# Splitting the 128-token block of a linear-attention kernel in two halves of 64 tokens

**Profile.** How to read it: one execution, slowest core, us unless ns; L and a number is a source line. 1 busy time by engine, 2 the same in 40 slices (tenths; PEclk the granted TensorE clock), 3 DMA queues, 4 the chain that set the end, 5 groups by cost and what they waited for, 6 DMA issues and landing times.

```text
span 380.6 us, 15255 instructions
## 1 busy us (share of the span) xinstructions
PE 341.6 (90%) x5677; PEld 301.2 (79%) x5678; DVE 242.7 (64%) x889; ACT 218.4 (57%) x513; POOL 129.7 (34%) x199
## 2 busy tenths in 40 slices
PE   4999999999999999999999999997517999999960
PEld 3778889897988989799798978986404999989960
DVE  3756476676757667676766767667683556666751
ACT  4876665665656566565755666551005777766620
POOL 2633122231323213132231323225436655434553
PEclk9999999999999999999999999999958999999996
DMA  6998000100100010010000000000000110000000
GB/s 220 339 340 331 4 9 2 32 18 2 30 2 14 0 28 16 0 28 0 14 14 14 14 0 14 3 15 17 13 16 28 37 37 16 22 14 16 22 22 14
DMA packets 11668, 16.88 MB, mean 44 GB/s; under 512 B 1488, under 2 KB 7792, under 8 KB 11120
## 3 DMA queue, kind: packets, MB, share of 16 engines
q1 hardware_dynamic: 10096, 13.22, 10.6%
q0 software_dynamic: 1536, 3.17, 2.6%
HBM read 10.05 MB, written 6.33 MB: 43 GB/s over the span
## 4 chain that ended last, share of the span: by engine, by line
PE 82%; DVE 5%; issue 4%; POOL 3%; ACT 2%; DMA 2%; DVEq 1%; POOLq 0%; SPq 0%; ACTq 0%
PE ps_p L1098 25%; PE ps_m L1210 8%; PE ps_p L1331 7%; PE ps_o L1341 7%; PE ps_s L1135 7%; PE ps_o L1172 5%; PE ps_m L1190 5%; PE ps_o L1155 4%; PE ps_t L1147 4%; PE ps_t L1204 4%; PE ps_o L1157 3%; POOL rows_all L561 1%; PE ps_o L1159 1%; DMA out_dram<-y,idx_to 1%; PE ps_t L1092 1%
## 5 line engine op out<-in xcount | busy, mean ns | idle before, releaser
L470 POOL TENSOR_TENSOR og<-num,rden 128x512 f32<-128x512 f32 x32 | 33.9, 1060 | 162.7 <-DVE num L767 162.7
L743 DVE SCALAR_TENSOR_TENSOR qk<-expo,relu 128x512 f32<-128x512 f32 x64 | 43.3, 693 | 19.0 <-ACT relu L582 19.0
L581 ACT ACTIVATE expo<-ps_p 128x512 f32<-128x512 f32 x64 | 38.4, 600 | 21.2 <-PE ps_p L1098 19.3
L613 ACT ACTIVATE probs_far<-ps_s 64x256 f32<-64x256 f32 x64 | 22.0, 376 | 49.4 <-DVE probs L751 49.4
L751 DVE TENSOR_TENSOR probs<-ps_s,causal 128x256 f32<-128x256 f32 x64 | 24.2, 419 | 34.1 <-PE ps_s L1135 29.9
L1157 PE MATMUL ps_o<-v,probs_far 64*64 64x65 f32 x512 | 44.9, 224 | 0.0
L1159 PE MATMUL ps_o<-v,probs 64*64 64x65 f32 x512 | 44.9, 224 | 0.0
L1098 PE MATMUL ps_p<-xt_hi,w_hi 128*128 128x256 f32 x128 | 40.2, 314 | 3.3 <-DVE w_lo L876 2.1
L1331 PE MATMUL ps_p<-xt_all,w_now 128*128 x312 | 41.6, 277 | 1.6 <-ACT expo L700 0.9
L1155 PE MATMUL ps_o<-v,probs 64*64 64x65 f32 x512 | 40.4, 218 | 0.6 <-issue 0.5
L1331 PEld LDWEIGHTS ps_p<-xt_all,w_now 128*128 128x128 f32 x312 | 37.8, 192 | 2.8 <-issue 2.6
(11 more groups left out here) (175 smaller groups left out, 848.1 us busy)
## 6 DMA issues: line engine op xcount, KB each, us to landing
lots<-rows_all SPq DMA_DIRECT2D x4, 1032.0 KB, 11.3
w_tab<-in_L_ffn_W_dram SPq DMA_DIRECT2D x1, 2048.0 KB, 9.6
x_in<-in_L_attn_x_dram SPq DMA_DIRECT2D x8, 128.0 KB, 2.8
w_full<-in_L_attn_w_qkv_dram SPq DMA_DIRECT2D x8, 128.0 KB, 3.0
x_res<-in_L_attn_x_dram SPq DMA_DIRECT2D x16, 64.0 KB, 1.8
w_full<-in_L_attn_w_qkv_dram SPq DMA_DIRECT2D x2, 256.0 KB, 4.3
w_full<-in_L_attn_w_gate_dram SPq DMA_DIRECT2D x2, 256.0 KB, 4.5
wo<-in_L_attn_w_out_dram SPq DMA_DIRECT2D x1, 512.0 KB, 5.8
```

The source lines that it names most:

```text
L470: nc.gpsimd.tensor_tensor(og[:].rearrange("p j h d -> p h j d"), num[:], rden[:].broadcast_to([P, 2, LOT, HD]), ALU.mult).then_inc(og_read ...
L581: nc.scalar.activation(expo[f % 2][:], ps_p[f % 2][:], ACT.Exp)
L743: nc.vector.scalar_tensor_tensor(qk[:, LOT * g + f, :, :, :].rearrange("p a b t -> p (a b t)"), expo[f % 2][:], 1.0, relu[f % 2][:], ALU.m ...
```

**Starting point.**

| | before |
|---|---|
| median of the runs | 382.72 us |
| profiled execution | 382.38 us, span 380.6 us |
| TensorE products busy | 341.6 us (90%) |
| weight loads busy | 301.2 us (79%) |
| VectorE busy | 242.7 us (64%) |
| ScalarE busy | 218.4 us (57%) |
| GpSimd busy | 129.7 us (34%) |
| chain that ended last, TensorE's share | 82% |

**Computes.**

```python
qkv = (x @ w_qkv).reshape(b, t, 3, H, D)          # b=2, t=1024, H=16, D=64
q, k, v = (qkv[:, :, 0], qkv[:, :, 1], qkv[:, :, 2])
gate = jax.nn.sigmoid((x @ w_gate).reshape(b, t, H, D))
q = jax.nn.elu(q) + 1.0
k = jax.nn.elu(k) + 1.0
k_cum = jnp.cumsum(k, axis=1)
kv = jnp.cumsum(k[..., None, :] * v[..., :, None], axis=1)
numerator = jnp.einsum('bthj,bthij->bthi', q, kv)
denominator = jnp.einsum('bthj,bthj->bth', q, k_cum)
out = numerator / (denominator[..., None] + 1e-06) * gate
x = layernorm(x + out.reshape(b, t, H * D) @ w_out)
h = mod(int32(x[:, 0] + x[:, 1]), 8); sel = [h, mod(h + 1, 8)]
for e in range(8):
    acc += (any(sel == e) / 2) * (maximum(x @ W1[e] + b1[e], 0) @ W2[e] + b2[e])
out = layernorm(x + acc)
```

**Patch.** A block of 128 tokens now has two states: one ahead of its first half, and one in the middle (mid). Each half has its own scores and masks; the blocks probs_far and their copy on ScalarE are gone. For the pairs 2 and 3 of each unit the token halves of keys and values are exchanged, so that all products of scores, state, attend and sums use one 64x64 section, spread over the four sections. Transposed x is kept with its first 64 tokens repeated behind the last, and the projections of these keys and values read it from token 64. Keys are transposed and summed a unit ahead; the second half's sums go to the bank of the transpositions. VectorE makes the numerator of the unit before, then both states, and masks the next unit's scores at the end. The last four units also sum keys and values, of their first half alone.

```diff
-        xt_hi = sb("xt_hi", [P, B, P], F32R)
-        xt_lo = sb("xt_lo", [P, B, P], F32R)
+        xt_hi = sb("xt_hi", [P, B, P + HD], F32R)
+        xt_lo = sb("xt_lo", [P, B, P + HD], F32R)
...
-        probs_far = [sb(f"probs_far{b}", [P, 2, LOT, HD]) for b in range(B)]
...
-
-        state = [sb(f"state{b}", [P, PAIRS, VW]) for b in range(B)]
...
+        def states(buffer):
+            flat = buffer[:].rearrange("p t d -> p (t d)")
+            return [flat[:, i * PAIRS * VW:(i + 1) * PAIRS * VW].rearrange("p (a d) -> p a d", d=VW) for i in range(B)]
+
+        state = [[sb(f"state{b}", [P, PAIRS, VW]) for b in range(B)], states(xt_all)]
+        mid = states(acc)
...
+        ps_s2 = ctx.enter_context(nc.psum_tensor("ps_s2", [P, 2, 512], F32))
+        ps_o2 = ctx.enter_context(nc.psum_tensor("ps_o2", [P, 2, 512], F32))
+        ps_s = [ps_s2[:, i, :] for i in range(2)]
+        ps_o = [ps_o2[:, i, :] for i in range(2)]
...
+        SUMMED = 4 * NR - 4
...
-            def far(u, b):
-
-                after(act, pe_o, u - 1)
-                for h in range(2):
-                    act.wait_ge(probs_ready, 2 * u + h + 1)
-                    last = nc.scalar.activation(probs_far[b][0:HD, h, :, :],
-                                                ps_s[h][0:HD, :].rearrange("p (a t) -> p a t", t=P)[:, :, HD:P], ACT.Copy)
-                last.then_inc(far_ready, 1)
...
             def split_x(r):
 
                 dve.wait_ge(pe_xt, r + 1)
-                turned = ps_t[:, 0:B * P].rearrange("p (b t) -> p b t", b=B)
-                nc.vector.tensor_copy(xt_hi[:], turned).then_inc(xt_half, 1)
+                turned = ps_s2[:, :, X_AT:X_AT + P]
+                first = slice(0, HD)
+                nc.vector.tensor_copy(xt_hi[:, :, 0:P], turned)
+                nc.vector.tensor_copy(xt_hi[:, :, P:P + HD], turned[:, :, first]).then_inc(xt_half, 1)
                 dve.wait_ge(xt_half, r + 1)
-                nc.vector.tensor_tensor(xt_lo[:], turned, xt_hi[:].bitcast(F32), ALU.subtract).then_inc(xt_ready, 1)
+                nc.vector.tensor_tensor(xt_lo[:, :, 0:P], turned, xt_hi[:, :, 0:P].bitcast(F32), ALU.subtract)
+                nc.vector.tensor_tensor(xt_lo[:, :, P:P + HD], turned[:, :, first], xt_hi[:, :, P:P + HD].bitcast(F32),
+                                        ALU.subtract).then_inc(xt_ready, 1)
...
 
                 dve.wait_ge(pe_s, u + 1)
                 after(dve, pe_o, u - 1)
-                for h in range(2):
-                    nc.vector.tensor_tensor(probs[b][:, h, :, :], ps_s[h][:].rearrange("p (a t) -> p a t", t=P)[:, :, 0:HD],
-                                            causal2[:].unsqueeze(1).broadcast_to([P, LOT, HD]), ALU.mult).then_inc(probs_ready, 1)
+                nc.vector.tensor_tensor(probs[b][:].rearrange("p h a t -> p h (a t)"), ps_s2[:, :, 0:LOT * HD],
+                                        causal2[:].unsqueeze(1).broadcast_to([P, 2 * LOT, HD]), ALU.mult)\
+                    .then_inc(probs_ready, 1)
 
             def numerator(u, g, b):
-                heads = [ps_o[h][:, 0:LOT * VW].rearrange("p (a d) -> p a d", d=VW) for h in range(2)]
-                gates = gate[b][:, 8 * g:8 * g + 8, :].rearrange("p (a h) d -> p h a d", h=2)
+                heads = ps_o2[:].rearrange("p s (i d) -> p (s i) d", d=P)
 
                 dve.wait_ge(pe_o, u + 1)
                 after(dve, og_ready, u)
-                for h in range(2):
-                    last = nc.vector.tensor_scalar(den[:, h, :, :], heads[h][:, :, HD:VW], 2.0, 2 * DEN_EPS, ALU.mult, ALU.add)
-                last.then_inc(den_ready, 1)
+                nc.vector.tensor_scalar(den[:], heads[:, :, HD:VW], 2.0, 2 * DEN_EPS, ALU.mult, ALU.add).then_inc(den_ready, 1)
                 dve.wait_ge(den_ready, u + 1)
                 nc.vector.reciprocal(rden[:], den[:]).then_inc(rden_ready, 1)
                 dve.wait_ge(gate_ready, u + 1)
-                for h in range(2):
-                    last = nc.vector.scalar_tensor_tensor(num[:, h, :, :], gates[:, h, :, :], 1.0, heads[h][:, :, 0:HD],
-                                                          ALU.add, ALU.mult)
-                last.then_inc(num_ready, 1)
-
-            def add_state(u, g, b, first):
-
+                nc.vector.scalar_tensor_tensor(num[:], gate[b][:, 8 * g:8 * g + 8, :], 1.0, heads[:, :, 0:HD],
+                                               ALU.add, ALU.mult).then_inc(num_ready, 1)
+
+            def add_states(u, r, g, b, first):
+
+                def lot(buffer):
+                    return buffer[:, LOT * g:LOT * g + LOT, :].rearrange("p a d -> p (a d)")
+
+                now, then = state[r % 2][b], state[1 - r % 2][b]
                 dve.wait_ge(pe_kv, u + 1)
-                lot = state[b][:, LOT * g:LOT * g + LOT, :].rearrange("p a d -> p (a d)")
                 if first:
-                    nc.vector.tensor_copy(lot, ps_m[:, KV:KV + LOT * VW]).then_inc(state_ready, 1)
+                    nc.vector.tensor_copy(lot(mid[b]), ps_m[:, KV:KV + LOT * VW]).then_inc(mid_ready, 1)
                 else:
                     dve.wait_ge(state_ready, u - 3)
-                    nc.vector.tensor_tensor(lot, ps_m[:, KV:KV + LOT * VW], lot, ALU.add).then_inc(state_ready, 1)
+                    nc.vector.tensor_tensor(lot(mid[b]), ps_m[:, KV:KV + LOT * VW], lot(now), ALU.add).then_inc(mid_ready, 1)
+                if within(u, SUMMED):
+                    dve.wait_ge(mid_ready, u + 1)
...
-            def unit(r, g, b):
+            def unit(r, parity, g, b, first=False):
                 m = 2 * r + g
                 u, lot = 2 * m + b, m + 1
                 ahead = within(lot, HALF_ROUNDS)
-                mask(u, b)
                 if within(u - 1, UNITS):
-                    if within(u - 1, UNITS - 4):
-                        add_state(u - 1, g if b else 1 - g, 1 - b, isinstance(u, int) and u <= 4)
                     numerator(u - 1, g if b else 1 - g, 1 - b)
...
                     if ahead:
...
@@ -869,6 +871,10 @@
                             group_rows(m - 2, g, part)
                     if g == 0 and within(r + 1, NR):
                         split_x(r + 1)
+                if within(u + 1, UNITS):
+                    mask(u + 1, 1 - b)
+                if b == 0 and ahead:
...
             def turn_x(r):
                 pe.wait_ge(x_in_sem, 16 * r + 16)
 
-                after(pe, ogt_ready, 4 * r - 3)
+                after(pe, probs_ready, 4 * r - 2)
                 for b in range(B):
-                    last = nc.tensor.transpose(ps_t[:, b * P:b * P + P], x_in[:, b, :], ident[:])
+                    last = nc.tensor.transpose(ps_s2[:, b, X_AT:X_AT + P], x_in[:, b, :], ident[:])
                 last.then_inc(pe_xt, 1)
...
-                rows = [t[:].rearrange("p b t -> p (b t)") for t in (xt_hi, xt_lo)]
                 a = LOT * g + f
                 for part in range(2):
+                    turned = HD if part and f >= 2 else 0
+                    rows = [t[:, :, turned:turned + P] for t in (xt_hi, xt_lo)]
                     cols = slice(256 * part + P * (a % 2), 256 * part + P * (a % 2) + P)
                     hi, lo = w_hi[:, a // 2, cols], w_lo[:, a // 2, cols]
-                    last = three(ps_p[f % 2][:, 256 * part:256 * part + 256], [(hi, rows[0]), (hi, rows[1]), (lo, rows[0])])
+                    last = three(ps_p[f % 2][:, 256 * part:256 * part + 256].rearrange("p (b t) -> p b t", b=B),
+                                 [(hi, rows[0]), (hi, rows[1]), (lo, rows[0])])
...
-            def project(lot, b, w, free, count, made):
-
-                pe.wait_ge(free, count)
-                hi, lo = w_hi[:, w, :], w_lo[:, w, :]
-                three(ps_p[b][:], [(xt_hi[:, b, :], hi), (xt_hi[:, b, :], lo), (xt_lo[:, b, :], hi)]).then_inc(made, 1)
+            def project(b, w, turned, cols):
+
+                hi, lo = w_hi[:, w, cols], w_lo[:, w, cols]
+                x_hi, x_lo = (t[:, b, turned:turned + P] for t in (xt_hi, xt_lo))
+                return three(ps_p[b][:, cols], [(x_hi, hi), (x_hi, lo), (x_lo, hi)])
 
             def project_v(lot, g, b):
-                project(lot, b, 4 + g, exp_done, 4 * lot + 3 + b, pe_v)
+                pe.wait_ge(exp_done, 4 * lot + 3 + b)
+                for swap in range(2):
+                    last = project(b, 4 + g, HD * swap, slice(256 * swap, 256 * swap + 256))
+                last.then_inc(pe_v, 1)
 
             def project_gate(lot, g, b):
-                project(lot, b, 6 + g, v_ready, 2 * lot + b + 1, pe_g)
+                pe.wait_ge(v_ready, 2 * lot + b + 1)
...
 
             def scores(g, b):
 
                 for a in range(LOT):
                     for h, part in enumerate(HALVES):
-                        for c, keys in enumerate(HALVES):
-                            last = nc.tensor.matmul(ps_s[h][keys, a * P:a * P + P - HD * c], qk[part, LOT * g + a, 1, b, keys],
```

(252 more changed lines are left out.)

51 lines of the change are left out of this document (23 added, 28 removed).

**Predicted.** The prediction took TensorE, without idle time in the eight attention rounds, as the bound. It set 15 us gained at the products against 14 us returned, mostly as waits for VectorE, and predicted 381 us, range 372 to 390.

**Outcome.** Run time stayed within half a per cent, up by 0.34%.

The changed kernel takes 383.39 us (median of 20 runs, 381.58 to 385.83) against 382.12 us (20 runs, 381.31 to 383.08) before: ratio 1.0034, 95% interval 1.0018 to 1.005. The 382.72 us of the table before is the median of three of these 20 runs. The kernel is 1.3 us slower; 381 us was forecast.

The account below looks back on a forecast made before the run.

Parts of the forecast that it names:

- faster more likely than slower: Chances given for the whole kernel's outcome: faster 0.47, within 0.3% 0.13, slower 0.40.
- new waits on VectorE: TensorE waiting for VectorE: 10 us at state additions, 3.5 us at the split of x; 14 us returned with the last round.
- The gain of the products: TensorE, each unit: scores gain 0.17 us, near-far 0.33, sums lose 0.03; 0.47 us a unit, 15 us over 32 units.
- 20 ns a pass for all kinds: TensorE after the change: four kinds of products, each 32 passes of one 64x64 section, 0.64 us each.
- The wait for the state additions: TensorE's next transposition of keys waits for both VectorE additions: about 0.35 us a unit, 10 us over 28 units.
- The wait for the split of x: Scores wait for four VectorE operations where two of 0.42 us stood: 0.5 us in seven rounds, 3.5 us.
- The forecast's way to a slower kernel: VectorE starts each numerator 0.3 us later, held by mask and last query-key rows; units stand 0.65 us, kernel 389 us.

**Why the prediction was right or wrong.**

The forecast was 381 us, between 372 and 390, with faster more likely than slower. The measured outcome is 1.3 us slower (383.39 against 382.12 us, ratio 1.0034), and its main cause is the form of TensorE's loop, not its products. The change made the loop's body two rounds long where it had one, a round being the work on 128 tokens. With that loop alone put into the kernel before, that kernel took 394.44 us, 12.4 more. With the loop written out in the changed kernel it took 374.74 us, 8.7 less than with the loop and 1.9% faster than before. And the kernel before, with its own loop written out, took 382.72 us, no difference that can be measured.

- **The step that failed: the sum had no term for the program itself.** It set 15 us gained at the products against 14 us of new waits on VectorE, and read all of TensorE's time as products and waits. At the branch back of the loop TensorE stands 3.32 us, with 0.35 and 0.91 us in the 7 us ahead of it, which no other engine ends, and the granted clock falls to 0.5 of full speed, the 1.2 GHz level, for 3.4 us after the stand; the twelve products there take 2.92 us in place of 1.69. The round with the branch takes 37.22 us, its neighbours 31.5. Written out, it takes 30.65, 6.6 less, and its neighbours about 30.7. Their gain, 0.75 and 0.87 us, and the 1.84 of the round in which the loop ended, with two such gaps of 0.87 and 0.66 us, are the smaller part.

- **Why this loop and not the old one.** From 110 to 245 us the kernel before moved one packet of 16,384 bytes on the instruction queue, the changed kernel 23: the old body was loaded in its first pass and then kept, the new one is loaded again. A round of the changed kernel takes about six packets (93 to 121 us), so two rounds are about twelve, 197 KB. Loading in straight order is not what costs: the kernel before, written out, moves 21 packets in that time and takes 382.72 us, and the changed one moves 24 and takes 374.74. Where TensorE stood at a branch, the code it went back to was loaded again; where the body was kept, it branched back without a stand (0.5 us or less). That it waits for this loading is the reading that fits, not one that a run isolates: the packet behind the branch took from 142.7 to 143.7 us, and TensorE went on at 145.34; nor is it shown why some of the gaps lie ahead of the branch. The Trainium skill, page "Runtime: NRT & Kernel Launch", section "Instruction fetch mechanics", gives TensorE an instruction memory of 128 KiB, refilled in blocks of 16 KiB. The packets' size agrees (16,384 bytes). The same section says that a taken branch whose target is not in the current window of two such pages waits until the target is fetched. The stand at the long body's branch agrees with that; the old body's branches, back over about six packets, don't, and there the measurement decides. One body of about six blocks was kept while one of about twelve was not; no run here shows the exact limit. VectorE's loop was doubled as well and stayed so in every form of the changed kernel, so what that costs is not measured.

- **The gain of the products, forecast as 0.47 us a unit (a quarter of a round), was too small.** In a round without a gap (156.7 to 189.4 us before, 158.7 to 190.1 after), with the time between two starts of TensorE put to the later one's step, state, attend, scores and sums take 3.08 + 3.96 + 3.15 + 2.45 = 12.64 us before and 2.79 + 2.18 + 2.76 + 3.05 = 10.78 after, and 0.75 of the 10.78 is the wait for the split of x into two parts on VectorE (the scores start 0.85 us after the product before them, elsewhere 0.1). That is 2.6 us a round, 0.65 a unit. The forecast set 20 ns a pass for all kinds; scores, spread over four sections, went at 15 (0.47 us for 31 passes), and attend products at 17 (0.51 us for 30). The sums took 0.60 us more a round inside the loop than before (3.05 against 2.45) and, with the loop written out, 0.41 less (2.04); why the loop slows them wasn't tried.

- **The wait for the state additions, forecast as 0.35 us a unit, was right in mechanism and too large for this kernel.** TensorE's next transposition of keys waits until VectorE has added the new sums to the states. The forecast's own terms, 2.05 us on VectorE less 0.32 and 1.43 on TensorE, give 0.30. The transpositions of keys take 2.14 us of a round before and 2.81 after, 0.17 a unit. The work of VectorE that was forecast as 2.05 us behind the products is 1.88 (it ends at 110.98, the products at 109.10). With the loop written out the transpositions take 3.55 us, 0.35 a unit as forecast. With VectorE adding the states ahead of the numerator the kernel took 381.14 us, 2.3 less.

- **The wait for the split of x, forecast as 0.5 us a round, was right in place and too small**: TensorE stood 4.6 us in seven of them. With x transposed into another bank, so that the scores no longer wait for the split, the kernel took 382.04 us, only about 1.3 less; in the round looked at, other steps took longer.

- **The range held the time and the direction was wrong.** In an ordinary round of the loop the change is worth 32.70 − 31.45 = 1.25 us, where the forecast's terms came to nearly nothing. Over the rounds those errors and the loop's missing 8.7 us nearly cancel, so a time 2.4 us from the forecast is luck and says little for the sum behind it. The forecast's way to a slower kernel was a numerator that VectorE starts 0.3 us later, 389 us; in the unit looked at VectorE was done 1.88 us behind the products where 2.05 was forecast, so the numerator was not the cause.

**What to carry to other kernels.**

In this kernel doubling the body of one loop cost 12.4 us by itself, more than the 7.3 us that the change gains without it (374.74 against 382.07). Before a change makes it longer (for a parity, a double buffer), count the instruction packets of a pass in the profile and see whether the next pass loads them again. If it does, write the loop out on the engine that bounds the kernel, or keep the body short; what the loops of the other engines cost wasn't tried here. Idle time of the bounding engine with no releaser, at the same point of a program's pass, is to be looked for at the branches first.

**What the runs showed of the hardware.**

TensorE stood 3.0 to 3.5 us at the branch back of a loop whose code was then loaded again, and the granted clock fell from 1.00 to 0.5 right behind it, for 3.4 us (6.8 us in the kernel before with the long loop). Here the stand so cost more than its own 3.32 us: the round took 5.7 us more than its neighbours, 37.22 against 31.5.

Each form of the changed kernel has a gap of 1.4 to 1.9 us ahead of the middle rounds, at 74 to 76 us, also without a branch on TensorE. In the changed kernel a packet of instructions moves then (75.5 to 76.5 us), but a packet at 74.8 us costs the kernel before nothing. What makes this gap wasn't tried and stays open.
